# Masking the last two groups' scores by a matmul and keeping their exponentials as weights

**Profile.** One profiled execution on the slowest core, in us unless ns is written; L12 is line 12 of the kernel. 1 busy time (PEld: TensorE's weight loads), 2 busy tenths in 40 slices (PEclk: granted clock), 3 DMA queues, 4 the chain that ended last, 5 costly groups with the idle time before them and its releaser, 6 DMA issues.

```text
span 186.5 us, 3912 instructions; the slowest of 8 cores (185.9 to 186.5 us)
## 1 busy us (share of the span) xinstructions
PE 180.5 (97%) x1237; PEld 172.2 (92%) x1237; DVE 166.6 (89%) x494; ACT 166.5 (89%) x411; POOL 11.5 (6%) x44
## 2 busy tenths in 40 slices
PE   7899999999999999999999999999999999999991
PEld 7799999999989999997999999799998999899851
DVE  1799999999986779998999999899999999997775
ACT  3199999999976999999899999899998999999584
POOL 8300000000000000000000000000000000000290
PEclk9999999999999999999999999999999999999999
DMA  5859999300000699535079970009985182006700
GB/s 131 207 180 327 299 336 327 135 0 4 0 4 6 155 230 254 127 123 179 4 148 259 218 258 2 4 12 184 239 244 213 28 226 105 4 3 98 267 6 4
DMA packets 7348, 25.87 MB, mean 139 GB/s; under 512 B 1584, under 2 KB 2720, under 8 KB 7328
## 3 DMA queue, kind: packets, MB, share of 16 engines
q1 hardware_dynamic: 7328, 25.62, 49.9%
HBM read 25.46 MB, written 0.16 MB: 137 GB/s over the span
## 4 chain that ended last, share of the span: by engine, by line
PE 90%; DVE 3%; DMA 3%; SPq 1%; issue 0%; ACT 0%; DVEq 0%
PE layer_ps L821 46%; PE second_ps L840 37%; PE second_ps L867 6%; DMA keys<-keys_t 3%; DVE layer_ps L706 2%; PE second_ps L821 1%; PE layer_ps L894 1%; PE second_ps L894 0%; DVE second_ps L706 0%; DVE second_ps L716 0%; ACT second_ps L548 0%; DVE kept L680 0%; SPq L405 0%; SPq L404 0%; SPq L371 0%
## 5 line engine op out<-in xcount | busy, mean ns | idle before, releaser
L821 PE MATMUL layer_ps<-keys,user_weights 128*128 128x200 f32 x504 | 96.2, 334 | 0.9 <-DMA keys<-keys_t 0.9
L500 ACT ACTIVATE hidden<-layer_ps,biases 128x200 f32<-128x200 f32 x250 | 93.5, 544 | 2.4 <-PE layer_ps L821 1.7
L821 PEld LDWEIGHTS layer_ps<-keys,user_weights 128*128 128x128 f32 x504 | 86.7, 189 | 2.8 <-issue 1.6
L643 DVE TENSOR_TENSOR hidden_low<-hidden,hidden_high 128x800 fp32r<-128x800 f32 x63 | 62.3, 989 | 4.9 <-ACT hidden_high L509 4.7
L509 ACT CAST hidden_high<-hidden 128x800 fp32r<-128x800 f32 x62 | 61.4, 990 | 0.7
L624 DVE SCALAR_TENSOR_TENSOR user_weights<-first_sb,key_weights 128x256 f32<-128x256 f32 x128 | 55.9, 480 | 1.5 <-PE layer_ps L821 1.4
L840 PE MATMUL second_ps<-hidden_high,w_high 128*128 128x400 f32 x126 | 52.1, 414 | 0.0
L840 PE MATMUL second_ps<-hidden_high,w_low 128*128 128x400 f32 x126 | 43.4, 344 | 0.0
L840 PE MATMUL second_ps<-hidden_low,w_high 128*128 128x400 f32 x126 | 43.2, 343 | 0.0
L524 ACT ACTIVATE hidden<-second_ps,second_sb 128x400 f32<-128x400 f32 x47 | 35.8, 764 | 0.1
L706 DVE SCALAR_TENSOR_TENSOR spread<-keys,spread 128x200 f32<-128x200 f32 x100 | 31.9, 364 | 0.0
(11 more groups left out here) (59 smaller groups left out, 64.0 us busy)
## 6 DMA issues: line engine op xcount, KB each, us to landing
keys<-keys_t SPq DMA_DIRECT2D x15, 800.0 KB, 14.0
spread<-kept_dram SPq DMA_DIRECT2D x8, 603.0 KB, 9.8
spread<-kept_dram SPq DMA_DIRECT2D x4, 804.0 KB, 10.6
spread<-kept_dram SPq DMA_DIRECT2D x8, 402.0 KB, 7.9
keys<-keys_t SPq DMA_DIRECT2D x4, 200.0 KB, 5.9
first_sb<-first SPq DMA_DIRECT2D x1, 256.0 KB, 3.2
first_sb<-first SPq DMA_DIRECT2D x1, 192.0 KB, 3.1
second_sb<-second SPq DMA_DIRECT2D x1, 129.5 KB, 6.1
```

The source lines that it names most:

```text
L500: last = nc.scalar.activation(hidden1[:, b, h, users(s)], layer1_bank(pair, h)[:, users(s)], ACT.Relu, bias=biases[:, h, user:user + 1])
L643: nc.vector.tensor_tensor(hidden1_low[:, b], hidden1[:, pair % HIDDEN1_BUFS], hidden1_high[:, b].bitcast(F32), ALU.subtract).then_inc(low1 ...
L821: last = nc.tensor.matmul(layer1_bank(pair, h)[:, users(s)], user_weights[:, b, s, h * P:(h + 1) * P], keys[:, pair % KEY_BUFS, users(s)], ...
```

**Old kernel.**

| what | us |
|---|---|
| time, median of 2 runs (188.59 to 188.64) | 188.61 |
| the profiled execution: its time | 188.73 |
| its span on the slowest core (the cores: 185.9 to 186.5) | 186.5 |
| TensorE matmul busy | 180.5 (97%) |
| VectorE busy | 166.6 (89%) |
| ScalarE busy | 166.5 (89%) |
| GpSimd busy | 11.5 (6%) |
| chain that ended last: TensorE's share | 90% |

**Task.**

```python
def _L0_rec_ref(query, keys, mask, W1, b1, W2, b2, W3, b3):     # keys (1024, 200, 128), mask (1024, 200) of 0 and 1
    qe = jnp.broadcast_to(query[:, None, :], keys.shape)
    att_in = jnp.concatenate([qe, keys, qe - keys, qe * keys], axis=-1)
    h = jax.nn.relu(att_in @ W1 + b1)                            # 512 -> 256
    h = jax.nn.relu(h @ W2 + b2)                                 # 256 -> 128
    scores = (h @ W3 + b3)[..., 0]
    mask_bool = mask > 0
    scores = jnp.where(mask_bool, scores, jnp.float32(-10000.0))
    probs = jax.nn.softmax(scores, axis=-1) * mask_bool.astype(scores.dtype)
    denom = probs.sum(axis=-1, keepdims=True)
    probs = jnp.where(denom > 0, probs / jnp.maximum(denom, 1e-12), jnp.zeros_like(probs))
    return jnp.einsum('bn,bnd->bd', probs, keys)
```

**Patch.** For groups 5 and 6 TensorE first writes the mask table times a weight of -2^126 into the score bank and adds the scores on top, so VectorE's predicated copy goes. The exponentials are written straight into the kept weights with their sum, in place of VectorE's product with the mask. What masked keys would add to the softmax's sum is their count, found once, times one exponential of the masked score, which ScalarE takes beside. The maximum reads one column more, which holds the masked score. GpSimd fills the mask matmul's weights at the start. Pairs 50 and 51 move from GpSimd and ScalarE to VectorE; pair 61 gets its product from VectorE and its sums from ScalarE, as pair 60 has. Pair 59 is pooled behind the last maximum, the last inverses go to columns of their own and are spread without waiting for the pooling, and 4 filling matmuls stand ahead of the last spread in place of 7.

```diff
+FAR_BELOW = -2.0 ** 126
...
 FIRST_LATE_ROW = QUADRANT - LATE_ROWS
+MASKED_ROWS = 4
...
 LAG_MASKED = 5
+LAG_COUNTED = 9
 LAG_SOFTMAX = 7
...
-POOLED_BY_ACT = 6
-SUMMED_BETWEEN = 2
-SUMMED_BEHIND_PRODUCT = 1
+POOLED_BY_ACT = 4
+SUMMED_BETWEEN = 3
+BEHIND_LAST_MAXIMUM = 1
...
 WARM_GAP = 2
-WARM_SPREAD = 7
+WARM_SPREAD = 4
...
     BY_ACT = range(FIRST_PAIR_BY_PE - POOLED_BY_ACT, FIRST_PAIR_BY_PE)
-    POOLED_BY_DVE = [p for p in range(N_PAIRS) if p not in BY_ACT and p != GROUP_START[-1]]
+    USERS_BY_ACT = range(2 * BY_ACT[0], 2 * FIRST_PAIR_BY_PE)
+    PRODUCT_PAIRS = (GROUP_START[-1], GROUP_START[-1] + 1)
+    POOLED_BY_DVE = [p for p in range(N_PAIRS) if p not in BY_ACT and p not in PRODUCT_PAIRS]
...
+    TOP_COLUMN_GROUP = 1
     EARLY_PAIRS = GROUP_START[FIRST_BY_PE - 1]
-    PRODUCT_PAIR = GROUP_START[-1]
...
         mask_int = sb("mask_int", [P, N_KEYS], I32)
-        masked = sb("masked", [P, N_KEYS])
+        masked = sb("masked", [P, N_KEYS], F32R)
+        mask_weights = sb("mask_weights", [P, P], F32R)
+        masked_count = sb("masked_count", [P, 1])
+        masked_top = sb("masked_top", [P, 2])
+        masked_exp = sb("masked_exp", [P, SPREAD_BY_PE])
+        late_sum = sb("late_sum", [P, SPREAD_BY_PE])
...
+        LATE_INVERSES = slice(2 * ROW + 1, 2 * ROW + 3)
         def inverses_of(g):
...
             if g == N_GROUPS - 1:
-                return second_ps[:, :, 0:2].rearrange("p q r -> p r q")
+                return layer1_ps[:, :, :, LATE_INVERSES].rearrange("p a h r -> p r (a h)")
             if g == FIRST_BY_PE:
...
             return (second_banks if row == 2 else layer1_banks)[q][:, 0:n]
-        def kept_sum_of(g):
-            return layer1_banks[0][:, 2 * ROW:2 * ROW + 1] if g == N_GROUPS - 1 else kept_sum[:]
...
+            at_rows = mask_weights[:].bitcast(F32)
+            pool.wait_ge(selectors_ready, QUADRANTS * LATE_ROWS)
+            nc.gpsimd.memset(at_rows, 0.0).then_inc(mask_weights_cleared, 1)
+            pool.wait_ge(mask_weights_cleared, 1)
+            for q in range(QUADRANTS):
+                for row in range(QUADRANT * q + QUADRANT - MASKED_ROWS, QUADRANT * (q + 1)):
+                    nc.gpsimd.memset(at_rows[QUADRANT * q:row + 1, row:row + 1], FAR_BELOW).then_inc(mask_weights_filled, 1)
+            pool.wait_ge(mask_weights_filled, QUADRANTS * MASKED_ROWS)
+            for q in range(QUADRANTS):
+                for row in range(QUADRANT * q + QUADRANT - MASKED_ROWS, QUADRANT * (q + 1)):
+                    nc.gpsimd.memset(at_rows[QUADRANT * q:row, row:row + 1], 0.0).then_inc(mask_weights_ready, 1)
             def products(pair):
...
-            pool.wait_ge(selectors_ready, QUADRANTS * LATE_ROWS)
+            pool.wait_ge(mask_weights_ready, QUADRANTS * MASKED_ROWS)
             pool.wait_ge(pooled_done, sum(p < FIRST_PAIR_BY_PE for p in POOLED_BY_DVE))
...
             g = FIRST_BY_PE - 1
-            pool.wait_ge(pooled_by_act, len(BY_ACT))
+            pool.wait_ge(pooled_by_act, len(USERS_BY_ACT))
             of_group = pooled[:, 2 * GROUP_START[g]:2 * GROUP_LAST[g] + 2].rearrange("p (a b) -> p a b", b=2)
...
-            def sum_products(pair):
-                act.wait_ge(products_done, BY_ACT.index(pair) + 1)
-                for s in range(2):
-                    product = spread_of(pair)[:, s]
-                    last = nc.scalar.activation(product, product, ACT.Copy,
-                                                accum_out=pooled[:, 2 * pair + s:2 * pair + s + 1])
-                last.then_inc(pooled_by_act, 1)
-            def sum_late_product():
-                act.wait_ge(late_product_done, 1)
-                for user in (2 * PRODUCT_PAIR, 2 * PRODUCT_PAIR + 1):
+            def sum_products(user):
+                act.wait_ge(products_done, BY_ACT.index(user // 2) + 1)
+                product = spread_of(user // 2)[:, user % 2]
+                nc.scalar.activation(product, product, ACT.Copy, accum_out=pooled[:, user:user + 1]).then_inc(pooled_by_act, 1)
+            def sum_late_product(pair):
+                act.wait_ge(late_product_done, PRODUCT_PAIRS.index(pair) + 1)
+                for user in (2 * pair, 2 * pair + 1):
                     product = late_row(user, N_KEYS)
...
                 last.then_inc(late_product_summed, 1)
+            def late_exponentials(g):
+                act.wait_ge(kept_written, 16 * QUADRANTS * (g - 1))
+                act.wait_ge(minus_top_done, g + 1)
+                top, at = minus_top[:, g % 2:g % 2 + 1], g - FIRST_BY_PE
+                nc.scalar.activation(kept[:, g % 2, 0:N_KEYS], score_ps[:, 0:N_KEYS], ACT.Exp, bias=top,
+                                     accum_out=late_sum[:, at:at + 1]).then_inc(exps_done, 1)
+                nc.scalar.activation(masked_exp[:, at:at + 1], masked_top[:, 1:2], ACT.Exp, bias=top).then_inc(masked_exp_done, 1)
...
                 if t == LATE_SOFTMAX_STEP:
-                    exponentials(FIRST_BY_PE)
+                    late_exponentials(FIRST_BY_PE)
                 for pair in pairs_at(t, LAG_HIDDEN2):
...
                         hidden_layer2(pair)
-            for pair in BY_ACT[:SUMMED_BETWEEN]:
-                sum_products(pair)
-            exponentials(N_GROUPS - 1)
-            for pair in BY_ACT[SUMMED_BETWEEN:-SUMMED_BEHIND_PRODUCT]:
-                sum_products(pair)
-            sum_late_product()
-            for pair in BY_ACT[-SUMMED_BEHIND_PRODUCT:]:
-                sum_products(pair)
+            for user in USERS_BY_ACT[:SUMMED_BETWEEN]:
+                sum_products(user)
+            late_exponentials(N_GROUPS - 1)
+            for user in USERS_BY_ACT[SUMMED_BETWEEN:]:
+                sum_products(user)
+            for pair in PRODUCT_PAIRS:
+                sum_late_product(pair)
...
+            def count_masked():
+                dve.wait_ge(masked_done, 1)
+                nc.vector.tensor_reduce(masked_count[:], masked[:].bitcast(F32), AX_X, ALU.add).then_inc(masked_counted, 1)
+            def find_masked_top():
+                dve.wait_ge(masked_counted, 1)
+                nc.vector.tensor_scalar(masked_top[:, 0:1], masked_count[:], 0.0, FAR_BELOW, ALU.is_le, ALU.mult
+                                        ).then_inc(none_masked_ready, 1)
+                dve.wait_ge(masked_score_ready, 1)
+                dve.wait_ge(none_masked_ready, 1)
+                nc.vector.tensor_tensor(masked_top[:, 1:2], masked_top[:, 0:1], masked_score[:], ALU.add
+                                        ).then_inc(masked_top_ready, 1)
+            def top_column():
+                dve.wait_ge(scores_done, TOP_COLUMN_GROUP + 1)
+                dve.wait_ge(masked_top_ready, 1)
+                nc.vector.tensor_copy(score_ps[:, N_KEYS:ROW], masked_top[:, 1:2]).then_inc(top_column_ready, 1)
             def hide_masked(g):
...
+            def find_late_top(g):
+                dve.wait_ge(scores_done, g + 1)
+                dve.wait_ge(top_column_ready, 1)
+                nc.vector.tensor_reduce(minus_top[:, g % 2:g % 2 + 1], score_ps[:, 0:ROW], AX_X, ALU.max,
+                                        negate=True).then_inc(minus_top_done, 1)
+            def bound_late_sums(g):
+                at = g - FIRST_BY_PE
+                masked_exp_of, sum_of = masked_exp[:, at:at + 1], late_sum[:, at:at + 1]
+                dve.wait_ge(exps_done, g + 1)
+                dve.wait_ge(masked_exp_done, at + 1)
+                dve.wait_ge(denominator_done, g)
+                nc.vector.scalar_tensor_tensor(out=exp_sum[:, 0:1], in0=masked_exp_of, scalar=masked_count[:, 0:1], in1=sum_of,
+                                               op0=ALU.mult, op1=ALU.add).then_inc(late_total_done, 1)
+                dve.wait_ge(late_total_done, at + 1)
+                dve.wait_ge(inverse_done, g)
+                nc.vector.scalar_tensor_tensor(out=denominator[:], in0=exp_sum[:, 0:1], scalar=LEAST_DENOMINATOR,
+                                               in1=sum_of, op0=ALU.mult, op1=ALU.max).then_inc(denominator_done, 1)
             def sums(g):
...
                     out=kept[:, g % 2, 0:N_KEYS], in0=mask_int[:], scalar=0.0, in1=score_ps[:, 0:N_KEYS],
-                    op0=ALU.is_gt, op1=ALU.mult, accum_out=kept_sum_of(g)).then_inc(kept_done, 1)
+                    op0=ALU.is_gt, op1=ALU.mult, accum_out=kept_sum[:]).then_inc(kept_done, 1)
...
                 nc.vector.scalar_tensor_tensor(out=denominator[:], in0=exp_sum[:, g % 2:g % 2 + 1],
-                                               scalar=LEAST_DENOMINATOR, in1=kept_sum_of(g), op0=ALU.mult, op1=ALU.max
+                                               scalar=LEAST_DENOMINATOR, in1=kept_sum[:], op0=ALU.mult, op1=ALU.max
                                                ).then_inc(denominator_done, 1)
...
                     dve.wait_ge(spread_done, 2 * (spread_first + 1 - FIRST_PAIR_BY_PE))
+                    if pair >= N_PAIRS - 2:
```

(77 more changed lines are left out.)

**Estimate beforehand.** TensorE was taken to bound the kernel up to the last scores, several engines the last 11 us. 0.94 us saved against about 0.15 us added put the last normalisation 0.7 us sooner: 188.0 us, range 187.5 to 188.6.

**Outcome.** Faster: a run takes 0.7% less time than it did.

| | before | after |
|---|---|---|
| time, median of all runs, us | 188.95 (10 runs) | 187.67 (11 runs) |
| ratio, 95% interval | | 0.993 (0.9919 to 0.9942) |
| a second comparison, on another chip, us | 188.67 | 187.27; ratio 0.9927 (0.9915 to 0.994) |
| TensorE busy in the profiled execution, us | 180.5 | 180.2 |
| VectorE, ScalarE, GpSimd busy, us | 166.6, 166.5, 11.5 | 167.5, 166.0, 11.4 |

What follows compares the result with a forecast made beforehand.

Steps and rivals of the forecast that it cites:

- the sum: The forecast's terms behind the last scores: 0.94 us saved, about 0.15 us added, last normalisation 0.7 us sooner, 188.0 us.
- Two links leave the chain: Behind the last scores: hiding masked scores (0.46 us) and the wait from exponentials to first spread go, 0.94 us together.
- The mask matmul costs 0.15 us: In front of group 5's scores, in TensorE's full stretch: about 0.15 us added; the second falls into TensorE's wait for ScalarE.
- VectorE's and ScalarE's ends meet: After the late products: VectorE done near 183.5 us, ScalarE near 183.6, last normalisation near 183.7, 0.7 us sooner.
- Small operations fit in between: Before the first late product: sums and inverse fit in, though queued behind pair 59 and a tiny extra exponential; no size given.
- The move of two pairs to VectorE costs little: Around group 5's scores: pairs 50 and 51, about 1.2 us, fill VectorE's 0.60 us wait and the 0.46 us of hiding.
- the counting of masked keys: From 65 us, where VectorE has slack (3.63 us busy of 5): the added counting comes at no cost.
- the 33 fills: Further fills on GpSimd, feared to hold up TensorE's full stretch together with VectorE's extra operations; no size of their own.
- The strongest way to the other side: Fills and VectorE's extra operations hold up TensorE, ScalarE ends last, nothing is won: 189.2 us; no chance of its own given.

**Why the prediction held, and which of its terms were off.**

The forecast was 188.0 us, 0.6 us below the 188.61 us that the kernel before had taken, with a range of 187.5 to 188.6. The kernel came out at 187.67 us with a ratio of 0.993: in the range, but with twice the gain that the sum gave. That it lies in the range is in part luck: beside it the kernel before took 188.95 us, 0.34 us more than the forecast stood on (from 188.61 us the measured ratio leads to 187.3 us, by estimate), and in the second comparison the changed kernel took 187.27 us, just below the range.

The main cause is as forecast, and it makes up about 0.9 of the 1.3 to 1.4 us: between the last scores and the last normalisation the chain lost VectorE's copy under the mask and VectorE's product with the mask, while the work behind it was shared so that VectorE and ScalarE still end together. From the start of the score matmuls of group 5 (pairs 56 to 59; group 6, the last, has pairs 60 to 63) to the last normalisation it takes 11.24 us where it took 12.24. With the copy put back alone this became 0.64 us longer, with the product put back alone 0.34, and 0.73 with the placing put back alone (pairs 50 and 51 to GpSimd and ScalarE, pair 61 to VectorE alone). These add to 1.71 us, more than the 1.00 that is there. Of the 0.73, 0.51 is a cost that the kernel before did not have: with the old placing GpSimd's product held one of the new small operations of VectorE, and with that operation given one tensor from SBUF the stretch was 0.51 us shorter. The other 0.2 us of overlap between the three was not taken apart.

- Two links leave the chain, 0.94 us: right at the point named. Counted from TensorE's first work on group 5's scores, mask matmul included, the last spread of the weights starts 0.94 us sooner (7.90 against 8.84 us), the first product with them 0.85 sooner (8.75 against 9.60).
- The mask matmul costs 0.15 us: this step failed. It measured 0.09 us, and the change gives it back: with no copy in group 5, the spread of that group's weights takes 0.89 us instead of 1.07 (1.08 with the copy put back). VectorE takes up the last scores after 6.87 us in both kernels. The net of this term is nought.
- VectorE's and ScalarE's ends meet, and the last normalisation starts 2.6 us behind the first product: right. It starts 2.52 us behind it (181.22 to 183.74); ScalarE's last sum ends 0.1 us ahead. ScalarE needed 1.77 us for five users, as computed from 0.355 each.
- Small operations fit in between: right by little. The first of them, VectorE's sum of the exponentials, stood until GpSimd's product ended, 0.30 us for 0.22, and the first late product waits on them and not on the spread. With six products left to GpSimd and not four, these end 9.1 us behind the scores' start and not 8.4, and the operation stood 0.84 us. The sum had no term for GpSimd holding a VectorE operation; with two pairs moved away from GpSimd it stayed small.
- The move of two pairs to VectorE costs little: right. Group 5's scores start at 171.8 to 172.1 us, before at 171.8, so the counting of masked keys and the 33 fills cost nothing to be seen, and VectorE still waits 0.35 us for the last scores. The pooling of pair 59 (0.7 us), moved behind the last maximum into the time in which VectorE had waited 0.59 us for the exponentials, makes that room, as an estimate from these rows has it (0.7 us against 0.35). No run takes this move back alone, nor the fewer filling matmuls, so what they are worth by themselves is not shown. The strongest way to the other side did not come about.
- Missed altogether: the time falls by a further 0.43 us outside the traced spans. The time exceeds the longest span by 2.2 us in the kernel before and by 1.8 us in the changed kernel and all its variants. That TensorE ends sooner is not the reason: with TensorE kept at work past the last normalisation it stayed at 1.79 us. With the last inverses' new place alone in the kernel before it fell to 1.88 us, but with that place taken back in the changed kernel it stayed at about 1.8 us. The cause is open.

The sum put the last normalisation 0.7 us sooner and gave 0.6 us of time. In the trace it is 0.90 us (11.27 against 12.17, mask matmul included), and the mask matmul's 0.15 us is most of the difference; with the 0.43 us outside the spans that makes 1.33 us, between the 1.28 and 1.40 us measured. Without those 0.43 us, which nothing in the forecast foresaw, the measured gain would have been 0.3 us above the forecast one, and not 0.7 to 0.8.

**What to carry to other kernels.**

At the end of a kernel, where engines wait for each other in turn, price a link by where its result is next waited for, and look also at the earlier group that runs the same code: it can give back more than the new instruction takes. Before leaving a tiny operation between two large ones, ask whether GpSimd runs a product at that moment and whether both inputs lie in SBUF; one value as a per-partition scalar (0.27 us for 0.84 here), or in PSUM (0.15 us), is enough to slip past. Compare time less span between two kernels as well as the spans, since a gain can lie there.

**What the runs showed of the hardware.**

- A VectorE operation on 128x1 elements with two tensors from SBUF took 0.84 us and ended within 0.02 us of GpSimd's running product; with one tensor, and both other values as per-partition scalars, it took 0.27 us under the same products. A like one with one tensor in PSUM took 0.15 us under a running product in the kernel before.
- Time less the longest core's span: 2.10 to 2.31 us in 49 runs of the kernel before with a granted clock of 0.98 or more, 1.74 to 1.86 us in 66 runs of the changed kernel and its variants, and much the same where the longest core was granted 0.92 to 0.94 (2.11 to 2.28 against 1.78 to 1.87). Why the kernels differ in this is open.
- A 128x128 matmul of fp32r on 200 columns took 0.09 us of TensorE's chain, at a granted clock of 0.99 or more.
